# y with channels on partitions, in an SSM and gated-FFN block

### Which function is being tuned?

```python
Y_diag = jnp.einsum('bcln,bcsn,bhcls,bcshp->bclhp', C, B, Lm, x)       # within a chunk
states = jnp.einsum('bcln,bhcl,bclhp->bchpn', B, decay_states, x)      # new state
sdo = jnp.exp(A_cum)                                                   # the growth
Y_off = jnp.einsum('bcln,bchpn,bhcl->bclhp', C, states, sdo)           # from before the chunk
y = Y_diag + Y_off + x * D[:, None]
y = y * jax.nn.silu(z)
y = y * jax.lax.rsqrt(jnp.mean(y * y, axis=-1, keepdims=True) + EPS) * norm_w
return y @ W_out
```

### Which lines change?

Both parts of y are now built with channels on partitions: for every head, a matmul with x times dt (64 columns) as weights and the masked decays (128 tokens) as the moving operand, and one with the state (64 columns) as weights and C times the growth (128 tokens) as the moving operand, add up in the same PSUM block. Head pairs lie in partitions 0 to 63 and 64 to 127. z is computed with channels on partitions too. The growth exp(cum) is stored by the first phase as rows per head and loaded by DMA, broadcast over partitions, 512 KB for each half of a chunk; POOL multiplies C into it. The skip term and the addition of y are one DVE instruction for each 128 channels. The squares are added up by ACT and POOL, and over partitions by a matmul with one column. The x transposes come in 4 groups of 4 where they came in 8 of 2. The order of every engine's body is new.

```diff
-            def z_part(n, i, first_tile):
-                product(z_ps[i][:, :], range(KD), KD, lambda k: x_hi[:, k, v], lambda k: x_lo[:, k, v],
-                        lambda k: w_hi[:, k, cols], lambda k: w_lo[:, k, cols]).then_inc(S["z_done"], 1)
+            def z_part(n, u, first_tile):
+                v = slice(HALO, W)
+                for b in range(2):
+                    cols = slice((2 * u + b) * P, (2 * u + b + 1) * P)
+                    last = product(z_ps[u][:, b * T:(b + 1) * T], range(KD), KD, lambda k: w_hi[:, k, cols],
+                                   lambda k: w_lo[:, k, cols], lambda k: x_hi[:, k, v], lambda k: x_lo[:, k, v])
...
+            def y_block(j, e, c):
+                return y_pair(j)[e * HEAD:(e + 1) * HEAD, c * P:(c + 1) * P]
             def diag(n, i, first_tile):
...
-                for m in range(HALF - 1, -1, -1):
-                    lead = 32 if m else 0
-                    lo = m * HEAD - lead
-                    hi = (m + 1) * HEAD
-                    last = nc.tensor.matmul(diag_ps[:, lo:hi], lm[:, i, m, :],
-                                            xd[:, c, h * 512 + lo:h * 512 + hi], start=True, stop=True)
+                for j in range(4 * h, 4 * h + 4):
+                    for e in range(2):
+                        at = j * P + e * HEAD
+                        last = nc.tensor.matmul(y_block(j, e, c), xd[:, c, at:at + HEAD], lm[:, i, 2 * (j - 4 * h) + e, :],
+                                                start=(c == 0 and j % 2 == 0), stop=False)
...
-                nc.tensor.matmul(off_ps[:, :], ct[:, c * P:(c + 1) * P], state[:, h * 512:(h + 1) * 512],
-                                 start=True, stop=True).then_inc(S["off_done"], 1)
+                before = state_in(i)
+                for j in range(4):
+                    for e in range(2):
+                        at = j * P + e * HEAD
+                        last = nc.tensor.matmul(y_block(4 * h + j, e, c), before[:, at:at + HEAD],
+                                                ct_grown[:, i % 2, 2 * j + e, :], start=False,
+                                                stop=(c == 1 and j % 2 == 1))
...
-            def y_turn(n, c):
...
+            def sum_squares(n):
+                for c in range(C):
+                    last = nc.tensor.matmul(pair_ps[1][:, c:c + 1], sq_total[:, c * P:(c + 1) * P], tri[:, P - 1:P],
+                                            start=True, stop=True)
...
+            def grow_ct(n, i):
+                nc.gpsimd.tensor_tensor(v, v, ct[:, c * P:(c + 1) * P].unsqueeze(1).to_broadcast([P, HALF, P]), ALU.mult)\
+                    .then_inc(S["ct_done"], 1)
...
-            def add_skip(n, i):
-            def from_before(n, i, first_tile):
-            def add_within(n, i):
+            def add_y(n, j):
+                nc.vector.scalar_tensor_tensor(xs[:, j, :], xs[:, j, :], skip_cols[:, j:j + 1], y_pair(j), ALU.mult,
+                                               ALU.add).then_inc(S["y_added"], 1)
...
+            def grow_rows_out(n):
+                act.wait_ge(cumrows_done, n + 1)
+                nc.scalar.activation(grow_row, cum_row, ACT.Exp).then_inc(grow_set, 1)
...
+            def load_grow(n, i, first_tile=False):
+                sp_.dma_start(ct_grown[:, i % 2, :, :].rearrange("p m l -> p (m l)"), unit_rows(grow_rows, n, i))\
+                    .then_inc(S[f"grow_loaded{i % 2}"], 16)
```

More of the change, by code:

```diff
@@ L18 @@
 HALO = 4
-N_DEC = 5
-D_CUM, D_DT, D_DT_TAIL, D_GROW, D_CHUNK = range(N_DEC)
+N_DEC = 4
+D_CUM, D_DT, D_DT_TAIL, D_CHUNK = range(N_DEC)
 def apart(eng, passed):
@@ L321, in keep_decays @@
                 k = keep[:, bass.ds(n, 1)].to_broadcast([P, N_HEAD])
+                k_row = keep[0:N_HEAD, bass.ds(n, 1)].to_broadcast([N_HEAD, P])
                 pool.wait_ge(grow_set, n + 1)
@@ L437, in body @@
                             act.wait_ge(kalo_done, n * KD)
+                        if not first_tile and m == KD - 2:
+                            act.wait_ge(grow_stored, 16 * n)
                         if not first_tile and m == KD - 1:
@@ L839, in ssm_phase @@
     HALF = N_HEAD // 2
+    QT = XT // 2
     ctx = ExitStack()
@@ L931, in heads, with half, state_in, state_out @@
             return ap.unsqueeze(-1).to_broadcast([P, ap.shape[-1], HEAD])
-        wo_raw = [t[:, :, :].rearrange("p c d -> p (c d)").rearrange("p (j d) -> p j d", d=DM) for t in (x_tok, gz)]
+        def half(h):
+            return slice(h * 512, (h + 1) * 512)
+        def state_in(i):
+            c, h = CH[i]
+            return mid_state if c else state[:, half(h)]
+        def state_out(i):
+            c, h = CH[i]
+            return state[:, half(h)] if c else mid_state
+        def y_pair(j):
+            at = (j % 2) * T
+            return y_ps[j // QT][j % QT // 2][:, at:at + T]
+        def squared(u):
+            return xd[:, u % 2, half(u // 2)]
+        sq_total = xd[:, 0, 512:512 + T]
+        wo_raw = [xs[:, :, :].rearrange("p c d -> p (c d)").rearrange("p (j d) -> p j d", d=DM), gz[:, :, :]]
         def steps(eng, body):
@@ L982, in body @@
                 sp_.dma_start(residual[:, :, :], rows(u_rows, n)).then_inc(S["rest_loaded"], 16)
+            load_x(0, True)
+            load_dec(0, True)
+            load_columns(0, True)
+            wov = w_out.rearrange("(j p) d -> p j d", p=P)
+            for i in range(2):
+                sp_.dma_start(wo_raw[i], wov[:, i * QT:(i + 1) * QT, :]).then_inc(S["wo_loaded"], 16)
+            for i in range(2):
+                load_grow(0, i, True)
+            sp_.wait_ge(S["w_lo_set"], KD)
+            for i in range(4):
+                load_cum(0, i, True)
+            def body(n, first_tile, last_tile):
                 if not last_tile:
-                    sp_.wait_ge(S["exp_done"], 8 * (n + 1))
+                    load_x(n + 1)
                     load_columns(n + 1)
[L986 to L992, removed]
+                    load_cum(n + 1, 0)
+                load_grow(n, 3)
+                load_grow(n, 2)
+                if not last_tile:
+                    load_cum(n + 1, 1)
+                if not first_tile:
+                    store_out(n - 1)
+                if not last_tile:
+                    load_grow(n + 1, 1)
+                    load_cum(n + 1, 3)
+                    load_cum(n + 1, 2)
+                    load_grow(n + 1, 0)
                     load_dec(n + 1)
+                load_rest(n, first_tile)
             steps(sp_, body)
@@ L1034, in add_and_gate @@
[L1034 to L1040, removed]
+                    if not first_tile:
+                        pool.wait_ge(S["off_done"], 8 * n)
+                        pool.wait_ge(S["state_set"], 4 * n)
+                elif i == 2:
+                    pool.wait_ge(S["off_done"], 8 * n + 4)
+                    pool.wait_ge(S["decayed"], 4 * n + 2)
+                else:
+                    pool.wait_ge(S["off_done"], 8 * n + 2 * i)
+                    pool.wait_ge(S["state_set"], 4 * n + i)
@@ L1054, in body @@
                 if not first_tile:
-                    add_and_gate(n - 1, 3)
-                    rms_factor(n - 1, 0)
-                    rms_factor(n - 1, 1)
+                    gate_y(n - 1, 2)
+                    sum_half(n - 1, 0)
+                grow_ct(n, 0)
+                if not first_tile:
+                    gate_y(n - 1, 3)
+                    sum_half(n - 1, 1)
+                    sum_all(n - 1)
+                grow_ct(n, 1)
+                if not first_tile:
+                    rms_factor(n - 1)
                     add_residual(n - 1, 0)
+                decay_state(n, 0, first_tile)
+                if not first_tile:
                     add_residual(n - 1, 1)
-                decay_state(n, 0)
-                decay_state(n, 1)
-                add_skip(n, 0)
-                decay_state(n, 2)
+                decay_state(n, 1, first_tile)
                 gate_y(n, 0)
-                add_and_gate(n, 1)
-                add_and_gate(n, 2)
-                decay_state(n, 3)
-            steps(pool, body)
-            add_and_gate(N - 1, 3)
-            for c in range(C):
-                rms_factor(N - 1, c)
-                add_residual(N - 1, c)
+                decay_state(n, 2, first_tile)
+                grow_ct(n, 2)
+                grow_ct(n, 3)
+                decay_state(n, 3, first_tile)
+                gate_y(n, 1)
+            steps(pool, body)
+            gate_y(N - 1, 2)
+            sum_half(N - 1, 0)
+            gate_y(N - 1, 3)
+            sum_half(N - 1, 1)
+            sum_all(N - 1)
+            rms_factor(N - 1)
+            add_residual(N - 1, 0)
+            add_residual(N - 1, 1)
         @block.scalar
@@ new lines, in z_tanh, with squares, y_high @@
+                nc.scalar.activation(gz[:, u, :], z_ps[u][:, :], ACT.Tanh, scale=0.5).then_inc(S["tz_done"], 1)
+            def squares(n, u):
```

(215 more changed lines are left out.)

498 lines of the change are left out of this document (216 added, 282 removed).

### What did one profiled run look like?

How to read it: one execution, slowest core, us unless ns; L and a number is a source line. 1 busy time by engine, 2 the same in 40 slices (tenths; PEclk the granted TensorE clock), 3 DMA queues, 4 the chain that set the end, 5 groups by cost and what they waited for, 6 DMA issues and landing times.

```text
span 2572.2 us, 45916 instructions
## 1 busy us (share of the span) xinstructions
PE 2450.7 (95%) x13776; PEld 2012.7 (78%) x13776; DVE 1943.0 (76%) x3869; ACT 1422.6 (55%) x3211; POOL 878.3 (34%) x868
## 2 busy tenths in 40 slices
PE   5999999999879999999999999999999999999998
PEld 4777777777658888887888888888788888888886
DVE  4777787777577777777777777777777777777776
ACT  4555555555465555555565555555655555556553
POOL 2424333342214333333333333333433333334333
PEclk8999999999989999999999999999999999999999
DMA  6233232323232222222222222222222222222310
GB/s 190 86 120 118 99 113 97 120 88 117 79 126 92 93 75 75 75 79 91 96 83 101 75 75 75 75 90 101 83 101 75 75 75 75 95 95 83 101 59 34
DMA packets 137962, 234.86 MB, mean 91 GB/s; under 512 B 19152, under 2 KB 61136, under 8 KB 137424
## 3 DMA queue, kind: packets, MB, share of 16 engines
q1 hardware_dynamic: 137936, 234.54, 26.5%
HBM read 164.22 MB, written 70.29 MB: 91 GB/s over the span
## 4 chain that ended last, share of the span: by engine, by line
PE 46%; issue 10%; DVE 6%; ACT 5%; DMA 3%; POOL 2%; SPq 1%; ACTq 0%; DVEq 0%; POOLq 0%
PE s_proj L1424 17%; PE s_off_ps L1424 6%; PE s_diag_ps L1506 5%; PE s_diag_ps L1424 5%; PE s_off_ps L1482 4%; PE s_state_ps L1424 3%; ACT ahead_w_in_raw L1119 3%; PE s_state_ps L1490 3%; PE s_turn L1519 2%; DMA ahead_w_in_raw<-cum_rows 2%; DVE ahead_w_in_raw L1234 2%; PE s_turn L1441 1%; ACT ahead_w_in_raw L1094 1%; DMA out<-s_gate 1%; POOL s_gate L1050 1%
## 5 line engine op out<-in xcount | busy, mean ns | idle before, releaser
L1234 DVE SCALAR_TENSOR_TENSOR ahead_w_in_raw<-s_proj,ahead_taps,ahead_w_in_raw 128x256 f32<-128x256 f32 x960 | 459.7, 479 | 215.8 <-ACT ahead_w_in_raw L1094 210.1
L1424 PE MATMUL s_proj<-s_x_hi,s_w_hi 128*128 128x260 f32 x1280 | 398.3, 311 | 26.0 <-DVE s_w_lo L1280 19.8
L1119 ACT ACTIVATE ahead_w_in_raw<-ahead_w_in_raw,s_cum 128x128 f32<-128x128 f32 x1024 | 324.8, 390 | 139.6 <-DMA ahead_w_in_raw<-cum_rows 139.6
L1424 PE MATMUL s_proj<-s_x_lo,s_w_hi 128*128 128x260 f32 x1280 | 364.1, 284 | 0.0
L1424 PE MATMUL s_proj<-s_x_hi,s_w_lo 128*128 128x260 f32 x1280 | 362.4, 283 | 0.0
L1050 POOL TENSOR_TENSOR s_gate<-s_gate,s_residual 128x512 f32<-128x512 f32 x64 | 82.1, 1283 | 809.5 <-DVE s_gate L1323 809.5
L1506 PEld LDWEIGHTS s_diag_ps<-ahead_w_in_raw 128*128 128x128 f32 x2048 | 250.7, 193 | 62.2 <-issue 62.2
L1107 ACT ACTIVATE ahead_w_in_raw<-ahead_w_in_raw 128x256 f32<-128x256 f32 x320 | 132.1, 413 | 300.1 <-DVE ahead_w_in_raw L1234 294.7
L1424 PEld LDWEIGHTS s_proj<-s_x_hi,s_w_hi 128*128 128x128 f32 x1280 | 243.5, 190 | 36.5 <-DVE s_w_lo L1280 20.3
L1424 PEld LDWEIGHTS s_proj<-s_x_lo,s_w_hi 128*128 128x128 f32 x1280 | 244.3, 191 | 8.9 <-issue 7.7
L1094 ACT ACTIVATE ahead_w_in_raw<-s_proj,ahead_tap_bias,ahead_taps 128x256 f32<-128x256 f32 x320 | 178.6, 558 | 120.1 <-PE s_proj L1424 118.8
(11 more groups left out here) (193 smaller groups left out, 6209.7 us busy)
## 6 DMA issues: line engine op xcount, KB each, us to landing
ahead_w_in_raw<-cum_rows SPq DMA_DIRECT2D x128, 512.0 KB, 3.8
s_xh<-xh_cols SPq DMA_DIRECT2D x32, 520.0 KB, 4.2
s_xl<-xl_cols SPq DMA_DIRECT2D x32, 520.0 KB, 5.2
f_u<-in_L_attn_u SPq DMA_DIRECT2D x16, 1024.0 KB, 5.4
xh_cols<-f_xs_hi SPq DMA_DIRECT2D x16, 1024.0 KB, 4.5
xl_cols<-f_xs_lo SPq DMA_DIRECT2D x16, 1024.0 KB, 6.9
s_gate<-gate_rows SPq DMA_DIRECT2D x32, 512.0 KB, 4.2
s_residual<-in_L_attn_u SPq DMA_DIRECT2D x32, 512.0 KB, 5.0
```

The lines of the kernel that those rows point to most:

```text
L1119: nc.scalar.activation(lm[:, i, g, :], lm[:, i, g, :], ACT.Relu, bias=cum[:, c, at:at + 1], scale=-1.0).then_inc(S["relu_done"], 1)
L1234: nc.vector.scalar_tensor_tensor(acc[:, q % 2, :], proj_ps[q % 2][:, t + 1:t + 1 + T], taps[:, j, t:t + 1], acc[:, q % 2, :], ALU.mult, AL ...
L1424: last = nc.tensor.matmul(out, a(k), b(k), start=(k == 0 and j == 0), stop=(k == blocks - 1 and j == 2))
```

### How fast was the old version?

| what | value |
|---|---|
| median time | 2571.29 us |
| the profiled execution's own time, and its span | 2573.9 us, 2572.2 us |
| PE busy | 2450.7 us, 95% |
| PE weight load busy | 2012.7 us, 78% |
| DVE busy | 1943.0 us, 76% |
| ACT busy | 1422.6 us, 55% |
| POOL busy | 878.3 us, 34% |
| DMA, mean | 91 GB/s |
| granted TensorE clock | 0.989 of full speed |

### What was expected?

The prediction took PE to bound the second phase: +2.2 us a pass one after another, -4.6 us for partial overlap, net -2.4 us or -77 us, waits -14 us at best; 2485 us, range 2420 to 2640.

### Did it help?

Faster: a run takes 4.6% less time than it did.

The changed kernel took 2453.69 us (2451.67 to 2454.51, 4 runs) against 2571.3 us before: a ratio of 0.9543, 95% interval 0.9527 to 0.956, 117.6 us less. The profiled execution has a span of 2452.8 us at a granted clock of 0.989, as before.

The account below looks back on a forecast made before the run.

Parts of the forecast that it names:

- PE bounds the second phase: Second phase: PE is 95% busy with short waits, so the change is priced in PE's issue intervals times 32 passes.
- z keeps its columns: z product in the second phase: 48 matmuls of 512 columns become 96 of 256, +0.5 us a pass.
- The y transposes go: PE in the second phase: two groups of eight transposes of y disappear, -1.6 us a pass.
- fewer switches: PE in the second phase: fewer switches to and from the x transposes, perhaps -0.5 us a pass.
- Sum of squares: PE in the second phase: work for the sum of squares adds +0.2 us a pass.
- One after another: Both parts of y on PE without overlap: 13.9 us; all terms so added give +2.2 us a pass, +70 us.
- The strongest way to the other side: New y blocks on PE: no overlap at all, time near 2630 us; slower was given 0.40.
- A partial overlap: New y blocks in different PSUM halves: two thirds of the time as likeliest, -4.6 us, net -2.4 us a pass.
- Waits come to about zero: PE's waits: fewer through DVE, new ones on POOL and the growth rows' DMA; together about zero, -14 us at best.
- DVE loses about a fifth of its by-head and adding work: DVE in the second phase: about a fifth less by-head and adding work, which removes some of PE's waits.

### Why was the prediction right, and which terms were mis-sized?

The main cause of the measured 117.6 us is that PE works on the blocks of y two at a time. Each head's block has 64-column weights and goes to PSUM partitions 0 to 63 or 64 to 127, and the program takes the halves in turn. Sixteen records with 128 moving columns (two records make one such float32 matmul) take 0.93 to 1.03 us. With every group kept to one half (y is then arranged wrongly, but the matmuls, their weights and their columns are the same), they took 1.89 us and the kernel 2639.8 us, slower than the 2575.5 us of the kernel before beside it. So without the overlap the change would lose some 64 us; the overlap brings 182 to 186 us. All the rest of the change together is a loss, carried by it. It isn't the narrow weights: the same matmuls in another order, four of one half and then four of the other, took 2540.5 us.

Point by point:

- *PE bounds the second phase, so the sum is made of PE's intervals.* Right. Sixteen transposes put in a second time cost 46 us, 1.4 us a pass of the 1.75 us that they take on PE.
- *z keeps its columns, +0.5 us a pass.* Right: 11.6 became 12.0 us.
- *The y transposes go, -1.6 us, and fewer switches give -0.5 us.* Right: 1.6 us went; the projections, where switches show, fell by 0.9 us and the x transposes rose by 0.4 us.
- *Sum of squares +0.2 us.* 0.4 us.
- Not in the sum: switches between full-width and 64-column matmuls. Each delays the next start by about 0.09 us, and there are twelve a pass, an estimate of 1.1 us. This is the most of the 0.3 us that the new state took more; another part lies within the time of y itself.
- *One after another, both parts of y would take 13.9 us where they took 10.3.* Nearly right: with every group in one half 14.5 us, where the kernel before has 10.0. The strongest way to the other side, no overlap at all at 2630 us, was priced well: 2640 us.
- *A partial overlap, two thirds of the time, -4.6 us a pass.* This is the mis-sized term. 7.9 us against 14.5 is 54% of the time: 6.6 us a pass less, an almost full overlap. The net of both parts of y was forecast as -1.0 us a pass and was -2.1. Nothing in the trace before had a pair of blocks in two halves, so its size could only be bounded. The Trainium skill ("TensorE: Matmul & The Clock Gate", Part 3) states that matmuls in different column groups of the array run concurrently. By that rule, the trace agrees: two records start within 0.01 us of each other, and sixteen take 0.93 to 1.03 us, not 1.89.
- *Waits come to about zero, -14 us at best.* Also too small. PE's waits fell from 1.7 to 1.0 us a pass, some 20 us in all: the wait for the updated state (28.9 us in 27 passes) went, and the new one for POOL's growth multiply is 28.4 us in 27 passes, while the smaller ones for the low part of y and the x transposes went without one in their place.
- *DVE loses about a fifth of its by-head and adding work, which removes some of PE's waits.* PE's waits for DVE went, but DVE's load did not: with 512 instructions fewer it was busy 1935.9 us instead of 1943.0, because the low part of y rose from 0.68 to 1.41 us an instruction and the convolution's output from 0.41 to 0.69 us. With seven eighths of POOL's growth multiply left out they took 0.92 and 0.62 us.
- Not in the sum: the first phase and the start of the second, up to 8 us later.

So the net was forecast as -2.4 us a pass and was -3.9. By -2.4 us alone the time would be 2494 us; the forecast of 2485 us takes in some 9 us of shorter waits, and 2453.7 us were measured. The direction rested on the overlap, and the chance of a faster kernel was given as little better than even (0.54). It was a bet on something that no trace had yet shown, and that it came out right was in part luck; only the runs afterwards measured it.

What remains in the pass is not POOL alone: with seven eighths of its growth multiply left out, the wait for it vanished (28.4 to 0.3 us), but only 10.5 us were gained, since PE then waited for ACT's rounding of x (18.6 us). Which of the orders would free both wasn't tried.

### What carries over to other kernels?

If a matmul's output has 64 rows, put neighbouring, independent ones into different halves of the PSUM partitions (narrower ones weren't tried here). Two at a time is worth more here than what the change adds in matmuls: one after another both parts of y take 14.5 us a pass where the kernel before had 10.0, and in turn 7.9. Keep them together in the order too, since each switch to or from them cost about 0.09 us. Price a change of layout by the starts of matmuls, not by the lengths of their records, and keep a term apart that no row bears out: here the overlap alone decided the sign. When a wait on one engine is taken away, look for the next one before counting all of it as gain.

### What did the runs show of the hardware?

- Overlap in float32. With 64-column weights and 128 moving columns, sixteen records in one half take 1.89 us, and one starts 0.11 us after the other. In turn between the halves sixteen take 0.93 to 1.03 us, and two start 0.007 us apart, the next two 0.11 us later.
- A switch between full-width matmuls and those with 64-column weights delays the next start by about 0.09 us: 0.52 us instead of 0.43 us after a 512-column float32 record, 0.21 us instead of 0.12 us after a projection.
- PE doesn't keep to the program's order of matmuls. With eight records of one half followed by eight of the other, sixteen took 1.51 us, and records of the next group started before the last three of the group ahead; with four records and four, 1.05 us. So the order matters less than having a partner within a few matmuls. At all 96 places in two kernels where groups of different halves met so, exactly three waiting records were passed over; that it is never more is not shown.
- DVE instructions with two SBUF inputs stretch beside POOL. The low part of y took 0.68 to 0.69 us in the kernel before, where one input lay in PSUM. In the changed kernel both lie in SBUF, and it takes 0.68 us at least, 1.41 us on the average and up to 2.67 us. DVE and then POOL in one stretch of it (start, length):

```profile
1480.40 2.34 DVE L1414 TENSOR_TENSOR s_y_lo<-s_gz,s_y_hi 128x512 fp32r<-128x512 f32 x1
```

```profile
1479.80 2.39 POOL L1080 TENSOR_TENSOR s_ct_grown<-s_ct_grown,s_ct 128x1024 f32<-128x1024 f32 x1
```

POOL's multiply began at 1479.80 us and ended at 1482.19 us; DVE's instruction began within it and ended at 1482.74 us, 0.55 us after POOL's end, a little less than an undisturbed length (0.68 us). The Trainium skill ("SBUF — State Buffer", section "SBUF: two separate sides") states that the port pair shared by DVE and GpSimd is an exclusive lock, held for a whole instruction; by that rule, the trace agrees. What it costs in this kernel wasn't measured by itself. With seven eighths of POOL's growth multiply left out, which shortened these instructions from 1.41 to 0.92 us, only 10.5 us were gained in all.
